# A graph layer with quantised weights: means on ScalarE, the barrier by halves, and unit 0's steps in another order

## The diff under test

- Stage A: the mean of the second norm (`nmean`) moves from VectorE to ScalarE, inside `spread`; VectorE's wait on its own sums goes.
- The low part of the value weight is computed in unit 13's phase and not before unit 0's.
- The rounding of the FFN weight (four steps after the exponents) moves from VectorE to GpSimd, and so do the rows of unit 14.
- Unit 15's second norm is done by halves: sums without a row sum, statistics, root and rows on ScalarE (`scale_half`), maximum by half. The floor of the maximum becomes an extra column of `amax_u`.
- The low part of the `qk` weight moves into the wait for the maximum; unit 1's exponents move behind unit 0's second statistics; half 0 of unit 0's third norm is done before half 1's statistics.
- TensorE does `values(0, 0)` before `qk(0)` and `values(0, 1)` right after it; five idle turns go. `scale_up(3)` moves from GpSimd to ScalarE, `add_magic(1)` behind unit 0's low parts.

```diff
 # GpSimd
+            def weight_rounded():
+                pool.wait_ge(wq_step, 5)
+                pool.tensor_scalar(wb, wb, MOST_MAGIC, LEAST_MAGIC, ALU.min, ALU.max).then_inc(wq_step, 1)
+                pool.tensor_tensor(wa.rearrange("p (e d) -> p e d", e=DT), ffn_w_sb[:],
+                                   fscale[:, 1:2].unsqueeze(1).to_broadcast([P, DT, D]), ALU.mult).then_inc(wq_step, 1)
+                pool.wait_ge(wq_step, 7)
+                pool.tensor_tensor(wa, wa, wb, ALU.add).then_inc(wq_step, 1)
+                pool.wait_ge(wq_step, 8)
+                pool.tensor_tensor(ffn_wq[:].rearrange("p e d -> p (e d)"), wa, wb, ALU.subtract).then_inc(ffn_wq_ready, 1)
+            def second_rows(k):
+                pool.wait_ge(ln_rstd[1], k + 1)
+                for i in range(UT):
+                    ins = pool.tensor_scalar(xn_all[:, UT * k + i, :], x_all[:, UT * k + i, :], nmean[:, i:i + 1],
+                                             rstd[:, 1, i:i + 1], ALU.add, ALU.mult)
+                ins.then_inc(ln_rows[1], 1)
+            weight_rounded()
+            second_rows(UNITS - 2)
...
             at_least_normal(2)
-            scale_up(AHEAD)
             rounded(2)
 # ScalarE
             def spread(n, k):
+                if n == 1:
+                    act.wait_ge(x1_added, UB * (k + 1))
+                    act.activation(nmean[:], sums[:], ACT.Copy, scale=-1.0 / D).then_inc(ln_moments[n], 1)
                 act.wait_ge(ln_moments[n], k + 1)
...
+            root_half(3, 0, half_step, 6, half_std)
+            scale_half(0, half_step, 8, half_step)
             act.wait_ge(prep_done, 1)
             act.copy(qk_w[0][:].rearrange("p e d -> p (e d)"), psum[:, PREP, :]).then_inc(weights_high, 1)
+            root_half(3, 1, ln_moments[1], UNITS, ln_std[1])
+            scale_half(1, ln_shift[1], UNITS - 1, half_step)
...
             move_xt(0)
+            scale_up(2)
             move_qk(0, 0)
             move_qk(0, 1)
             move_q(1)
             move_v(0, 0)
+            scale_up(AHEAD)
             high_relations(0, 0)
 # TensorE
-            idle_turns(QK[1], 5)
+            pe.wait_ge(weights_low, 1)
+            pe.wait_ge(xt_low, 1)
+            values(0, 0)
             qk(0)
+            values(0, 1)
             turn_q(1)
-            values(0, 0)
             ffn(1)
             relations(0)
             turn_q(2)
-            values(0, 1)
             ffn(2)
 # VectorE
-                mean(1, k)
                 if nxt3:
                     first_norm(k + 3, 1 - par, j3)
                 if after(k, 1):
                     see_amax(k - 1)
...
                 scale_and_shift(1, k)
+                if final == UNITS - 3:
+                    dve.wait_ge(weights_high, 1)
+                    low(wv_t[1][:].rearrange("p e d -> p (e d)"), wv_raw, wv_t[0][:].rearrange("p e d -> p (e d)"), weights_low)
...
             first_rows(2, 0)
-            dve.wait_ge(weights_high, 1)
-            low(wv_t[1][:].rearrange("p e d -> p (e d)"), wv_raw, wv_t[0][:].rearrange("p e d -> p (e d)"), weights_low)
             phase_a(0, 0, 1)
...
+            last = UNITS - 1
+            dve.wait_ge(bias_added, UNITS)
+            add_gnn_half(last, 0)
+            stats_half(0, half_step, last)
+            dve.wait_ge(ln_std[1], last)
+            dve.reciprocal(rstd[:, 1], std[:, 1]).then_inc(ln_rstd[1], 1)
+            aggregate_half(0, half_step, 5, half_step)
+            add_gnn_half(last, 1)
+            invert_half(0, half_std, 2, half_step, 7, half_step)
+            stats_half(1, ln_stats[1], last)
+            aggregate_half(1, ln_stats[1], 1, ln_moments[1])
+            see_amax_half(0, half_step, 9)
+            invert_half(1, ln_std[1], UNITS, ln_rstd[1], UNITS, ln_shift[1])
+            see_amax(last - 1)
+            see_amax_half(1, half_step, 10)
...
             spread_out(0, 2)
+            dve.wait_ge(weights_high, 2)
+            low(qk_w[1][:].rearrange("p e d -> p (e d)"), psum[:, PREP, :], qk_w[0][:].rearrange("p e d -> p (e d)"), weights_low)
             most_of_all(0, 2)
             dve.wait_ge(amax_ready, 2)
-            dve.tensor_scalar(amax[:, 0:1], amax[:, 0:1], AMAX_FLOOR, None, ALU.max).then_inc(scale_step, 1)
...
             second_half_rows()
-            dve.wait_ge(weights_high, 2)
-            low(qk_w[1][:].rearrange("p e d -> p (e d)"), psum[:, PREP, :], qk_w[0][:].rearrange("p e d -> p (e d)"), weights_low)
-            take_exponents(1)
...
             add_ffn_half(0, 1)
             dve.wait_ge(x2_added, 2)
+            normalise_half(2, 0, half_std, 3, half_step, 16, half_step)
             stats_half(1, ln_stats[2])
             aggregate_half(1, ln_stats[2], 1, ln_moments[2])
-            normalise_half(2, 0, half_std, 2, half_step, 10, half_step)
+            take_exponents(1)
             normalise_half(2, 1, ln_std[2], 1, ln_rstd[2], 1, ln_rows[2])
+            for b in range(UB):
+                low_xt_half(0, b)
             add_magic(1)
-            low_xt(0)
-            take_exponents(2)
             low_qk(0, 0)
             low_qk(0, 1)
+            take_exponents(2)
             add_magic(2)
```

More of the change, by code:

```diff
@@ L157, in adj_ffn_kernel @@
         rstd = sb("rstd", [P, 4, UT])
-        amax_u = sb("amax_u", [P, UNITS])
+        amax_u = sb("amax_u", [P, UNITS + 2])
         amax_p = sb("amax_p", [P, 2])
@@ L268, in half, with tile_at @@
             return buf[:, bass.ds(t, NT), :] if not isinstance(k, int) else buf[:, t:t + NT, :]
+        def tile_at(k, i):
+            return UT * k + i
         def half_of(buf, b):
@@ L278, in after @@
             return k >= first if isinstance(k, int) else True
+        w_flat = ffn_w_sb[:].rearrange("p e d -> p (e d)")
+        wa, wb = (half(xn_all, UNITS - 1, b).rearrange("p t d -> p (t d)") for b in range(UB))
         x_loaded = [sem("x_loaded_even"), sem("x_loaded_odd")]
@@ L422, in _ @@
                       allow_small_or_imprecise_dtypes=True).then_inc(consts_ready, 1)
+            pool.memset(amax_u[:, UNITS + 1:UNITS + 2], AMAX_FLOOR)
             pool.wait_ge(gnn_loaded, 32)
@@ L467, in add_rows @@
                 pool.wait_ge(ln_rows[3], k + 1)
-                for b in range(UB):
-                    ins = pool.tensor_tensor(half(x_all, k, b), half(x_all, k, b), half(xn_all, k, b), ALU.add)
+                for i in range(UT):
+                    ins = pool.tensor_tensor(x_all[:, tile_at(k, i), :], x_all[:, tile_at(k, i), :], xn_all[:, tile_at(k, i), :],
+                                             ALU.add)
                 ins.then_inc(base_ready, 1)
@@ L598, in phase_a @@
                 nxt3 = final is None or final + 3 < UNITS
-                if final == UNITS - 1:
-                    root(1, k)
-                    return
                 if nxt2:
@@ L604, in phase_a @@
                 spread(1, k)
+                if final == UNITS - 2:
+                    return
                 if nxt3:
@@ L629, in _, with scale_half @@
                 phase_a(2 * j + 2, 0)
-            for k in range(UNITS - 3, UNITS):
+            for k in range(UNITS - 3, UNITS - 1):
                 phase_a(k, k % 2, final=k)
+            def scale_half(b, shift_of, nth, rows_of_half):
+                act.wait_ge(shift_of, nth)
+                act.wait_ge(ffn_wq_ready, 1)
+                for i in range(b * NT, (b + 1) * NT):
+                    t = UT * (UNITS - 1) + i
+                    ins = act.activation(xn_all[:, t, :], x_all[:, t, :], ACT.Identity,
+                                         scale=rstd[:, 3, i:i + 1], bias=shift[:, 3, i:i + 1])
+                ins.then_inc(rows_of_half, 1)
+            root_half(3, 0, half_step, 6, half_std)
+            scale_half(0, half_step, 8, half_step)
             act.wait_ge(prep_done, 1)
             act.copy(qk_w[0][:].rearrange("p e d -> p (e d)"), psum[:, PREP, :]).then_inc(weights_high, 1)
+            root_half(3, 1, ln_moments[1], UNITS, ln_std[1])
+            scale_half(1, ln_shift[1], UNITS - 1, half_step)
             def scale_up_halves():
@@ L703, in _ @@
             move_q_half(1, q_turned, q_t_ready)
-            root_half(2, 0, half_step, 9, half_std)
-            scale_up(2)
+            root_half(2, 0, half_step, 15, half_std)
             root_half(2, 1, ln_moments[2], 1, ln_std[2])
             move_xt(0)
+            scale_up(2)
             move_qk(0, 0)
@@ L1021, in _ @@
             idle_turns(QK[1], 8)
-            for b, rows_in, nth in ((0, half_step, 11), (1, ln_rows[2], 1)):
+            for b, rows_in, nth in ((0, half_step, 17), (1, ln_rows[2], 1)):
                 pe.wait_ge(rows_in, nth)
@@ L1226, in normalise, with stats_half @@
                 ins.then_inc(ln_rows[n], 1)
-            def stats_half(b, stats_of):
+            def stats_half(b, stats_of, k=0):
                 for i in range(b * NT, (b + 1) * NT):
-                    ins = dve.bn_stats(stats[:, i], x_all[:, i, :])
```

(68 more changed lines are left out.)

## What the kernel has to compute

```python
# x: (32, 256, 256) f32, adj: (256, 256) f32; layernorm over the last axis, without scale and shift
x = x + (adj @ layernorm(x)) @ gnn_weight + bias

x2d = layernorm(x)                                     # all 32 x 256 rows
x_scale = 448 / max(abs(x2d).max(), 1e-12)             # one number for all rows
w_scale = 448 / max(abs(ffn_weight).max(), 1e-12)
x_fp8 = clip(x2d * x_scale).astype(float8_e4m3fn)
w_fp8 = clip(ffn_weight.T * w_scale).astype(float8_e4m3fn)
x = x + (x_fp8 @ w_fp8.T) / x_scale / w_scale

n = layernorm(x); q, k, v = n @ Wq.T, n @ Wk.T, n @ Wv.T
rel = adj.T * (q @ k.T)
rel = rel / norm(rel, axis=2)
x = x + rel @ v
# then a small network on a few flagged rows adds marks to 32 columns of them
x = x + marks(layernorm(x))
```

## The kernel as it stood

| what | value |
|---|---|
| median of 3 runs | 457.64 us (457.34 to 457.75) |
| the profiled execution's own time | 457.35 us |
| its span in the trace | 455.6 us |
| TensorE matmul busy | 415.1 us, 91% |
| VectorE busy | 391.0 us, 86% |
| ScalarE busy | 321.9 us, 71% |
| GpSimd busy | 263.9 us, 58% |

### One profiled run, no edit

How to read it: one execution, slowest core, us unless ns; L and a number is a source line. 1 busy time by engine, 2 the same in 40 slices (tenths; PEclk the granted TensorE clock), 3 DMA queues, 4 the chain that set the end, 5 groups by cost and what they waited for, 6 DMA issues and landing times.

```text
span 455.6 us, 9547 instructions
## 1 busy us (share of the span) xinstructions
PE 415.1 (91%) x2742; PEld 363.9 (80%) x2742; DVE 391.0 (86%) x1108; ACT 321.9 (71%) x791; POOL 263.9 (58%) x267
## 2 busy tenths in 40 slices
PE   8989999999966989999999999999999999487990
PEld 7878787878865888999999999999999989474540
DVE  4889999999889797899999999999999889886740
ACT  2387878777734367889888898889888987435840
POOL 3424242333201656999999999999999544715105
PEclk9999999999999899999999999999999999879995
DMA  7887000000000000011101110011101111101000
GB/s 250 312 243 221 0 0 0 0 0 0 1 0 1 1 1 3 0 46 46 46 0 46 46 46 20 26 46 46 41 5 46 47 47 46 46 3 50 5 1 12
DMA packets 19509, 20.47 MB, mean 45 GB/s; under 512 B 872, under 2 KB 19360, under 8 KB 19360
## 3 DMA queue, kind: packets, MB, share of 16 engines
q1 hardware_dynamic: 18416, 19.38, 12.9%
q10 hardware_dynamic: 688, 0.66, 0.5%
q0 software_dynamic: 384, 0.19, 0.3%
HBM read 11.74 MB, written 8.49 MB: 44 GB/s over the span
## 4 chain that ended last, share of the span: by engine, by line
PE 59%; DVE 23%; issue 8%; ACT 4%; POOL 3%; DVEq 2%; DMA 1%; SPq 0%; POOLq 0%; ACTq 0%
PE psum L997 9%; PE psum L963 9%; PE psum L973 9%; PE psum L984 9%; DVE stats L1200 5%; DVE amax_u L1345 4%; DVE x_all L1337 4%; PE psum L945 3%; PE psum L926 3%; PE psum L1007 2%; PE psum L858 2%; PE psum L841 2%; PE psum L1088 2%; PE psum L920 2%; PE psum L870 2%
## 5 line engine op out<-in xcount | busy, mean ns | idle before, releaser
L428 POOL TENSOR_TENSOR x_all<-x_all,q_rows 128x1024 f32 (+1 forms) x16 | 37.7, 2354 | 77.9 <-DVE buf_w L1224 39.1
L483 POOL TENSOR_TENSOR rel_low<-buf_r,rel_high 128x256 fp32r<-128x256 f32 x64 | 59.4, 950 | 28.7 <-ACT rel_high L683 27.7
L567 ACT ACTIVATE xn_all<-x_all,nmean (+1 forms) x120 | 59.6, 498 | 6.2 <-ACT nmean L662 2.8
L578 ACT ACTIVATE xn_all<-x_all,shift,rstd (+1 forms) x120 | 62.2, 593 | 2.0 <-DVE shift L1264 1.2
L469 POOL TENSOR_TENSOR x_all<-x_all,xn_all (+1 forms) x32 | 45.9, 1456 | 14.7 <-DVE v_high L1746 12.6
L1200 DVE BATCH_NORM_STATS2 stats<-x_all 128x6 f32 (+1 forms) x128 | 44.6, 408 | 1.7 <-DMA x_all<-in_x 1.2
L461 POOL TENSOR_TENSOR q_rows<-buf_t,buf_m 128x512 bf16<-128x512 f32 x30 | 40.0, 1355 | 9.5 <-DVE buf_t L1423 9.5
L675 ACT CAST qk_t_high<-psum 128x512 fp32r<-128x512 f32 x32 | 18.5, 578 | 20.7 <-PE psum L963 20.7
L655 ACT ACTIVATE buf_n<-x_all,shift,rstd 128x256 f32 (+1 forms) x60 | 32.7, 594 | 0.0
L858 PE MATMUL psum<-adj_t,buf_w 128*128 128x256 f32 x128 | 29.6, 384 | 3.1 <-DVE buf_w L1224 3.1
L858 PE MATMUL psum<-adj_t,buf_n 128*128 128x256 f32 x128 | 29.7, 385 | 1.8 <-DVE buf_n L1224 1.5
(11 more groups left out here) (229 smaller groups left out, 1266.4 us busy)
## 6 DMA issues: line engine op xcount, KB each, us to landing
out<-x_all SPq DMA_DIRECT2D x16, 512.0 KB, 2.9
x_all<-in_x SPq DMA_DIRECT2D x15, 512.0 KB, 4.3
mlp_sb<-in_mlp SPq DMA_DIRECT2D x1, 1255.5 KB, 8.6
x_all<-in_x SPq DMA_DIRECT2D x2, 256.0 KB, 3.4
adj_t<-in_adj_turned ACTq DMA_DIRECT2D x1, 256.0 KB, 3.4
gnn_w_sb<-in_gnn_w ACTq DMA_DIRECT2D x1, 256.0 KB, 4.4
ffn_w_sb<-in_ffn_w SPq DMA_DIRECT2D x1, 256.0 KB, 7.8
q_t<-in_wv_turned SPq DMA_DIRECT2D x1, 256.0 KB, 8.0
```

The source lines that it names most:

```text
L483: ins = pool.tensor_tensor(rel_t[1][:, b, m], rel_32[:, b, m], rel_t[0][:, b, m].bitcast(F32), ALU.subtract)
L567: ins = act.activation(xn_all[:, UT * k + i, :], x_all[:, UT * k + i, :], ACT.Square, bias=nmean[:, i:i + 1], accum_out=squares[:, i:i + 1])
L578: ins = act.activation(xn_all[:, UT * k + i, :], x_all[:, UT * k + i, :], ACT.Identity, scale=rstd[:, n, i:i + 1], bias=shift[:, n, i:i + 1])
```

## Measured

About level: a run takes 0.4% less time than it did.

The changed kernel takes 455.74 us (median of 6 runs, 455.5 to 456.61) against 457.69 us before (6 runs); the ratio is 0.996, with a 95% interval of 0.9948 to 0.9972. It is faster by 0.4%, 1.95 us. The profiled execution takes 455.5 us, with a span of 453.5 us.

A forecast was written before the change was run, and what follows sets the result against it. Two nearly even circles were taken to bound the first stage, and VectorE's own chain the barrier's end. Terms: +0.4 - 0.9 - 1.9 - 0.2 - 0.4 = -3.0 us, giving 454.6 us, range 451.6 to 457.4.

The forecast's parts named there:

- The start: Before unit 0's sums on VectorE: half of a 1.94 us stretch holding the value weight's low part is won, minus 0.9 us.
- The first stage: Moving the mean from VectorE to ScalarE keeps the period or lengthens it by 0.03 us: plus 0.4 us over 13 units.
- two nearly even circles: In the first stage: VectorE almost full, and a round through VectorE, TensorE and ScalarE of 7.35 us; each unit takes 7.4 us.
- the feared 0.3 us a unit: First stage, strongest way to slower: 0.3 us on each of 15 units, 4.5 us, giving 458.7 us; chance of slower 0.11.
- The barrier: Before the maximum: weight's rounding and unit 15's rows leave VectorE, about 3.3 us, less 1.4 us for handovers: minus 1.9 us.
- The floor of the maximum: At the barrier: the floor of 0.15 us and its step vanish, minus 0.2 us.
- Behind the maximum: Values start earlier, GpSimd's rounding of units 1 and 2 comes no earlier, TensorE waits for turned rows: minus 0.4 us.
- TensorE's waits for the turned rows: Behind the barrier: TensorE now waits for the turned rows where values filled the time; no separate size given.

## Review

### Why the total was nearly right, and one step wrong

The forecast was 454.6 us, 3.0 us less than before; measured are 455.74 us, 1.95 us less. Two gains carry the result: the root of unit 0's second norm comes 1.68 us earlier, and the stretch from unit 13's root to the maximum over all units has become 2.61 us shorter. Two losses take back some two fifths: the first stage turns 0.09 us a unit slower, 1.18 us over 13 units, and from the maximum to unit 1's `qk` 0.59 us is lost where a gain was forecast. That the total came within 1.2 us is in part luck: three gains were put too low, one loss too low, and one loss was taken for a gain, and these errors offset each other.

- The start: the low part of the value weight was taken to cost half of a gap of 1.94 us, 0.9 us. Between the two traces the start is 1.68 us shorter (executions differ there: 1.0 to 1.9 us), and with that subtraction alone put back ahead of unit 0 the kernel took 457.65 us. The term was mis-sized because the row was read as a gap: VectorE was in the subtraction for 2.05 us, from 18.92 us on, and GpSimd's bias addition ran until 20.42 us. Unit 0's sums begin 3.2 us earlier for it; the rest of that is lost again, since the mean on ScalarE stands behind a copy that waits for TensorE until 20.18 us.
- The first stage: the forecast saw two nearly even circles, VectorE's own and one through TensorE, ScalarE and VectorE, and put the mean's move from the first into the second at a loss of 0.4 us. The mechanism was right, the size was 1.18 us (the feared 0.3 us a unit was 0.09). VectorE now waits 1.19 us a unit for ScalarE's root, where it had not waited before. What VectorE was relieved of was also put too low: 1.16 us a unit and not 0.3, since the mean stood there until GpSimd had done. With the mean alone put back the units were 7.40 us apart again, not 7.49; the kernel still took 455.74 us, as the mean of unit 14 then fell upon GpSimd's rounding of the weight (0.73 us to the maximum) and TensorE was at 1.2 GHz in the first FFN products (0.63 us). Two of its six executions, with a higher mean clock, took 454.40 and 454.74 us, which is a hint that the loss reaches the end. So the 1.18 us are shown as a loss of the stage, and not as one of the end.
- The barrier: 1.9 us were forecast for taking the weight's rounding and unit 15's rows from VectorE, and 2.61 us came. With the rounding alone put back the stretch was 1.47 us longer and the kernel took 457.29 us. The rest, 1.14 us, belongs to unit 15's norm by halves, its rows on ScalarE, unit 14's rows on GpSimd and unit 14's mean on ScalarE together; it wasn't taken apart.
- The floor of the maximum: 0.2 us were forecast, and the way from the maximum to the scale is 0.48 us shorter (2.09 to 1.61 us). The floor's own step was 0.19 us, as forecast. The other 0.3 us are TensorE's clock: the two products that spread the maximum took 0.80 us before, at 1.2 GHz after 3.43 us without work, and take 0.49 us now, at 2.4 GHz.
- Behind the maximum: a gain of 0.4 us was forecast, on the ground that GpSimd's rounding of units 1 and 2 "comes no earlier". This is the step that failed: counted from the scale, unit 1's `qk` came 1.07 us later. The lead over the kernel before, 3.59 us at the scale and 3.99 us at unit 0's first `qk` product, shrank to 2.46 us at unit 2's rounding, for that rounding did not merely keep its place: the first step of the chain that feeds it, unit 1's exponents, had been moved behind unit 0's second statistics, and the magic addition behind unit 0's low parts. Counted from the scale, unit 2's rounding came 1.13 us later than before. TensorE's waits for the turned rows came as forecast, 1.10 us each for units 1 and 2. With the old order in all steps behind the maximum, and the low part of the `qk` weight left in its new place, the stretch from the maximum to unit 1's `qk` was 33.87 us instead of 35.57 and the kernel took 453.37 us, 3.9 us under the kernel before, 457.28 us in those runs. So the new order as a whole costs 1.70 us. Which of its steps does is open: with only the magic addition and unit 2's exponents put back the kernel took 458.09 us; in its trace unit 0's first values products started 1.36 us later than in the changed kernel and ran 0.93 us longer, with TensorE at 1.2 GHz.

The main cause of the outcome is thus that VectorE was relieved at the two places where the chain ran through it alone, the start (1.68 us) and the barrier (2.61 us), while 1.18 us were lost on a new wait for ScalarE in the first stage, and 0.59 us net from the maximum to unit 1's `qk`, where the new order cost 1.70 us.

### What to carry to other kernels

A small operation that lasts seven times as long in one place as in another (1.16 against 0.16 us) can hold a wait, though the profile counts it as busy: look for what ended when it ended, before moving it. When two circles of engines have nearly the same period, taking work from one onto the other changes which one holds the stage, and the stage can turn slower although the busiest engine became idle. In a prologue that fills a long pipeline, starting the first unit's products earlier is worth little if the step that feeds the second and third unit is put behind it; compare the leads at several marks, and see where they shrink.

### What the runs showed of the hardware

VectorE's mean of 128 x 4 numbers took 0.16 us where GpSimd was idle (124.08 us of the kernel before) and 1.16 us where GpSimd's addition of 128 x 1024 numbers had begun before it, and it ended with that addition, in a form with two inputs in SBUF and in one with a single input (70.17 + 1.17 = 71.34 us against 71.31 us). The subtraction of 128 x 512 numbers took 2.05 us beside that addition and 0.68 us later; two rows of 128 x 256 took 1.47 us beside GpSimd's minimum and maximum, 0.73 us without. Four rows of statistics took 1.40 us beside that addition (71.66 us of the changed kernel) and as long without it, and the reduction of the maximum 1.22 us beside GpSimd (123.61 us) and 1.19 us on average in the first stage. The Trainium skill, on the page "SBUF — State Buffer", section "Who interferes with whom", states that VectorE and GpSimd share a pair of ports, that an operation of VectorE with two inputs in SBUF, or a `tensor_scalar` in its two-port mode, can't run beside one of GpSimd that reads SBUF, and that the later one waits until the other has ended. The traces agree in all four cases; that the one-input mean and the two rows ran in the two-port mode is by that rule, no row shows the mode.

TensorE's granted clock fell to 1.2 GHz for some microseconds behind the barrier, in each kernel at another place: in the kernel before from 135 to about 138.5 us, after 3.43 us without work, and again from 149 to 152 us, in the changed one from 141 to 144 us, where it did little but idle turns; with the magic addition and unit 2's exponents put back from 148 to about 151.4 us, after idle stretches of 2.44 and 1.23 us with four transposes between. With the old order, whose five idle turns stand in the second of these gaps, it was at 1.2 GHz from about 139 to 142.5 us and at 2.4 GHz from 143 to 156 us.
